# Delta rule on one core: the block inverse is merged from the 32x32 products that it needs, with its sign left negative

## Chip, cores and metric

The kernel runs on one core of one Trainium2 chip. The metric is the device time of one execution in microseconds. The kernel before took 1767.38 us (median of three runs, 1759.42 to 1767.98). The execution whose trace is read here took 1766.24 us, with a span of 1764.4 us from the program's first to its last instruction.

## The reference

The program is two transformer layers on a tensor of 4 x 512 x 256 in fp32: attention and experts, then a gated delta rule and experts, each with a residual and a layer norm behind it. The change lies in the gated delta rule, which has 12 heads with keys of 128 and values of 32:

```python
def step(S, inp):
    qt, kt, vt, gt, bt = inp
    S = S * jnp.exp(gt)
    delta = (vt - kt @ S) * bt
    S = S + kt[:, None] * delta[None, :]
    return (S, qt @ S)
```

It runs over 512 steps for each of the 4 sequences and 12 heads, with q and k from a projection, a short convolution over 4 steps, silu and an l2 norm.

## The kernel before

The kernel computes the recurrence in chunks of 128 tokens. One head has `TILES` = 16 tiles (4 sequences, `BATCH`, by 4 chunks, `CH`). In each chunk the deltas solve a triangular system whose matrix is the identity plus a strictly triangular 128x128 matrix A; the kernel inverts it once for each tile and then, chunk by chunk, multiplies by the inverse U. All of it lies in `layer1_delta_rule`, with one program for each engine: SP issues DMAs, PE multiplies, ACT and DVE evict and scale, POOL inverts small blocks.

Four steps make one inverse.

- *Spread* (`spread_blocks`, L1443 to L1450). The four 32x32 blocks on the diagonal of each of the 16 matrices `AT` are written to DRAM in four DMAs and read back so that each of the 64 blocks lies on one partition of `blk`.
- *Substitute* (`substitute`, POOL, L1845 to L1861). 60 steps of a product and a subtraction give minus the inverse of every block. Then two `tensor_scalar` change the sign: one writes the transposed block to `blkT` (L1860), one `blk` itself (L1861).
- *Gather* (`gather_blocks`, L1452 to L1469). SP sends `blkT` and `blk` to DRAM and reads them back as diagonal blocks, four DMAs into `L32` and four into `U32`.
- *Merge* (`level2_x`, `level2_l`, `level2_u`, `level3`, PE, L1591 to L1622). Level 2 joins 32x32 blocks to 64x64, level 3 joins these to 128x128. Level 2 multiplies whole 128x128 matrices through `times` (L1572): x = A L32, of which ACT cuts two blocks with a changed sign into `X2` (`keep_x2`), then l = U32 X2, to which DVE adds `L32` (`keep_l`, L1937). PE turns the sum, and ACT copies that as `U` (L1811). Level 3 multiplies 64x64 blocks (L1615, L1621), with ACT's cuts between (`cut`, L1777).

Every group of four tiles, one sequence, has a PSUM bank, `LB[b]`; the merge goes over the four banks in `ORDER`.

Work is ordered by hand. Each engine's program has `recur(n)`, the recurrence of head n with the projections and convolutions of head n + 2 between its chunks, and then `turn(n + 1, n + 2)`. In `turn`, PE transposes the keys of head n + 1 (`turn_keys`), correlates keys and queries of head n + 2 (`correlate`, eight pieces, each waiting for DVE's `weigh_keys` of an earlier one, L1924), and last merges the inverse of head n + 1. `recur` opens with a wait for the last cut of U (`u3_e`). ACT's `turn` scales the turned keys (`keep_keys`, L1790) and then evicts the merge. DVE's `turn` gates the output of head n, weighs the correlations, and ends with `keep_l`; its next `recur` opens with R (L1966) and the four scans of the decays (L1907). SP's queue for one round holds the weights, `gather_blocks(n + 1)`, half of the decays (`alpha`), `spread_blocks(n + 2)`, the other half, the store and the next values and gates, in this order.

Of the kernel before, what the change touches and what calls it, by code (L numbers as in the profile page):

```python
# [1336 lines left out]
def layer1_delta_rule(nc, d, carried, kept):  # L1337
# [8 lines left out]
    with ctx:  # L1346
# [6 lines left out]
        def sem(name):  # L1353
# [19 lines left out]
        U32, L32, X2 = (kept.wide[:].rearrange("p (n t c) -> p n t c", n=3, t=TILES)[:, n, :, :] for n in range(3))  # L1373
        U, L = sb("U", [P, TILES, P]), sb("L", [P, TILES, P])
# [17 lines left out]
         decayed, kk, attn, blk_out, blk_in, subst, turned_l, inverted, l_out, u_out, l_back, u_back, k_turned, k_ready, x2, x2_e,  # L1392
         l2, l2_e, u2, u2_e, x3, x3_e, u3, u3_e, from_k, from_q, r_ready, fs_ready, solved, eps_ready, added, s_ready, s_dec,
         o_ready, mean_ready, rms_ready, o_done, stored, cchain, nchain, rchain) = (sem(n) for n in (
            "consts", "proj", "scaled", "conved", "silued", "squared", "summed", "nsum_ready", "n_turned", "n_half",
            "n_ready", "pow_ready", "decayed", "kk", "attn", "blk_out", "blk_in", "subst", "turned_l", "inverted",
            "l_out", "u_out", "l_back", "u_back", "k_turned", "k_ready", "x2", "x2_e", "l2", "l2_e", "u2", "u2_e", "x3", "x3_e", "u3", "u3_e",
# [15 lines left out]
        ORDER = (0, 3, 1, 2)  # L1413
        block = ctx.enter_context(nc.Block())

        @block.sync
        def _(sp):
# [34 lines left out]
            def gather_blocks(n):  # L1452
                sp.wait_ge(turned_l, n + 1)
                sp.dma_start(l_blk.rearrange("j c s t -> (j c) (s t)"), blkT[:].rearrange("p s t -> p (s t)")).then_inc(l_out, 16)
                sp.wait_ge(inverted, n + 1)
                sp.dma_start(u_blk.rearrange("j c s t -> (j c) (s t)"), blk[:].rearrange("p s t -> p (s t)")).then_inc(u_out, 16)
                sp.wait_ge(l_out, 16 * n + 16)
                if n:
                    sp.wait_ge(l2_e, BATCH * n)
                else:  # L1460
                    sp.wait_ge(zeroed, 3)
                sp.sem_inc(sp_carrier)
                for j in range(NB):
                    r = slice(BLK * j, BLK * (j + 1))
                    sp.dma_start(L32[r, :, r], l_blk[j, :, :, :].rearrange("c s t -> s c t")).then_inc(l_back, 16)
                sp.wait_ge(u_out, 16 * n + 16)
                for j in range(NB):
                    r = slice(BLK * j, BLK * (j + 1))
                    sp.dma_start(U32[r, :, r], u_blk[j, :, :, :].rearrange("c s t -> s c t")).then_inc(u_back, 16)  # L1469
# [55 lines left out]
        def _(pe):  # L1525
# [44 lines left out]
            def times(b, left, right):  # L1570
                for c in range(CH):
                    last = nc.tensor.matmul(LB[b][:, c, :], left[:, b * CH + c, :], right[:, b * CH + c, :], start=True, stop=True)  # L1572
                return last

# [28 lines left out]
            def level2_u(n):  # L1603
                for i, b in enumerate(ORDER):
                    pe.wait_ge(l2_e, BATCH * n + i + 1)
                    for c in range(CH):
                        last = nc.tensor.transpose(LB[b][:, c, :], L[:, b * CH + c, :], ident[:])
                    last.then_inc(u2, 1)

            def level3(n):  # L1610
                for i, b in enumerate(ORDER):
                    pe.wait_ge(u2_e, BATCH * n + i + 1)
# [1217 lines left out]
```

## Time and profile before

| | before |
|---|---|
| median of the runs | 1767.38 us |
| profiled execution | 1766.24 us |
| its span | 1764.4 us |
| PE busy | 1472.0 us, 83% of the span |
| DVE busy | 1063.2 us, 60% |
| ACT busy | 667.4 us, 38% |
| POOL busy | 635.6 us, 36% |
| mean granted PE clock | 0.924 |
| instructions | 27832 |

The span is what the trace covers; the profiled execution's own time is 1.8 us longer. PE, DVE, ACT and POOL are the engines for matrix products, vectors, activations and general work; PEld is PE's weight load, which overlaps its products, and SPq is SP's queue of DMA issues. A busy share is an average over stages of different kinds, so it does not tell what bounds one stage; the rows further down are of single stretches. Granted clock 1.00 is 2.4 GHz, 0.5 is 1.2 GHz. An fp32 product of PE stands in the trace as two records.

### The profile page before, as it was taken

What the parts mean: (1) busy time and instruction counts of PE and PEld (TensorE: products, weight loads), DVE (VectorE), ACT (ScalarE), POOL (GpSimd) and SP (SyncE); (2) the same over time, 40 slices, a digit from 0 to 9 for tenths busy, and PEclk for the clock granted to TensorE, in tenths of its full rate; (3) what the DMA queues carried; (4) which work ended last, traced back from release to release, by engine and by line L of the source; (5) the groups of instructions that cost most, each with busy time, mean ns of one, the idle gap of its engine ahead of it and who ended that gap; (6) DMA issues with size and microseconds to landing.
All of it is one profiled execution on the core that took longest, in us unless ns stands there. A gap on an engine that the chain in (4) does not pass through costs nothing. (4 is left out here: it accounts for less than half of the span.)

```text
span 1764.4 us, 27832 instructions
## 1 busy us (share of the span) xinstructions
PE 1472.0 (83%) x10556; PEld 1004.1 (57%) x10556; DVE 1063.2 (60%) x2458; ACT 667.4 (38%) x1320; POOL 635.6 (36%) x1037
## 2 busy tenths in 40 slices
PE   5788988898699997675899999999999997687872
PEld 3455555555456654332666576666666686564661
DVE  4566767666324553676577777787777732346442
ACT  3354434343223213544445544545444522122112
POOL 3010101000000000018666866787667862101443
PEclk7799999999889998888899999999999976797996
DMA  2000000000022002231243234412442223511454
GB/s 65 1 1 1 13 25 1 9 17 2 14 83 77 24 24 72 99 71 29 62 84 65 37 69 84 84 39 48 85 84 50 40 38 72 165 48 43 98 129 130
DMA packets 222486, 96.38 MB, mean 55 GB/s; under 512 B 165865, under 2 KB 211090, under 8 KB 222354
## 3 DMA queue, kind: packets, MB, share of 16 engines
q1 hardware_dynamic: 216978, 82.02, 19.7%
q0 software_dynamic: 5376, 12.59, 2.8%
q8 instruction: 84, 1.38, 0.3%
q14 instruction: 48, 0.39, 0.1%
HBM read 62.89 MB, written 31.69 MB: 54 GB/s over the span
## 5 line engine op out<-in xcount | busy, mean ns | idle before, releaser
L1881 DVE SCALAR_TENSOR_TENSOR carried_x<-d_prep,k_cw,carried_x 128x511 f32<-128x511 f32 (+2 forms) x288 | 214.2, 746 | 23.9 <-ACT carried_x L1731 17.2
L1857 POOL TENSOR_TENSOR d_blk<-d_blk,k_small 64x30 f32<-64x30 f32 (+4 forms) x360 | 202.4, 562 | 28.2
L1535 PE MATMUL d_prep<-k_hT,k_w 128*128 128x512 f32 x384 | 188.3, 614 | 15.7 <-DVE carried_x L1881 5.3
L1853 POOL TENSOR_TENSOR k_small<-d_blk 64x30 f32<-64x30 f32 (+4 forms) x360 | 191.1, 531 | 27.3
L575 DVE TENSOR_REDUCE a_top<-a_turn 128x4 f32<-128x512 f32 (+3 forms) x240 | 148.7, 651 | 61.5 <-PE a_turn L239 47.6
L441 ACT ACTIVATE a_probs<-a_acc 128x896 f32<-128x896 f32 x128 | 116.2, 916 | 121.6 <-PE a_acc L278 90.9
L1566 PE MATMUL d_prep<-d_kq 128*128 128x256 f32 x384 | 101.2, 402 | 48.2 <-DVE d_AT L1924 25.8
L498 POOL TENSOR_SCALAR a_stack<-a_parts 128x64 bf16<-128x64 bf16 x128 | 29.2, 262 | 253.9 <-DVE a_parts L560 253.9
L1566 PEld LDWEIGHTS d_prep<-d_kq 128*128 128x128 f32 x384 | 67.4, 193 | 84.1 <-DVE d_AT L1924 38.3
L1731 ACT ACTIVATE carried_x<-d_prep,k_cw 128x512 f32<-128x512 f32 x96 | 65.9, 687 | 126.2 <-PE d_prep L1535 126.1
L1535 PEld LDWEIGHTS d_prep<-k_hT,k_w 128*128 128x128 f32 x384 | 68.0, 196 | 76.2 <-issue 52.9
L1777 ACT ACTIVATE k_wide<-d_rec 32x128 f32<-32x128 f32 (+1 forms) x144 | 42.9, 305 | 114.6 <-PE d_rec L1572 111.6
L971 DVE SCALAR_TENSOR_TENSOR f_y<-f_sum,f_gates,f_y 128x256 f32<-128x256 f32 x128 | 53.1, 477 | 52.7 <-PE f_sum L845 52.6
L238 PE MATMUL a_turn<-a_kS,a_qS 128*128 128x128 bf16 (+3 forms) x256 | 66.3, 317 | 16.2 <-DVE a_top L575 12.0
L845 PE MATMUL f_sum<-f_w,f_h 128*128 128x256 f32 x320 | 78.1, 383 | 0.2 <-DVE f_y L971 0.2
L830 PE MATMUL f_hid<-f_xT,f_w 128*128 128x512 f32 x160 | 77.7, 614 | 0.0
L845 PEld LDWEIGHTS f_sum<-f_w,f_h 128*128 128x128 f32 x320 | 59.7, 190 | 26.6 <-issue 20.8
L1572 PE MATMUL d_rec<-k_wide,d_AT 128*128 128x128 f32 x384 | 49.7, 293 | 25.3 <-DMA k_wide<-mid_l_blk 25.3
L1707 ACT ACTIVATE d_kq<-carried_x 128x512 f32<-128x512 f32 x96 | 60.4, 629 | 26.4 <-DVE carried_x L1881 23.9
L894 ACT ACTIVATE f_h<-f_hid,f_b 128x512 f32<-128x512 f32 x40 | 27.5, 687 | 102.2 <-PE f_hid L830 102.1
L1572 PEld LDWEIGHTS d_rec<-k_wide,d_AT 128*128 128x128 f32 x384 | 49.3, 209 | 26.6 <-DMA k_wide<-mid_l_blk 26.1
L1937 DVE TENSOR_TENSOR d_L<-d_rec,k_wide 128x512 f32<-128x512 f32 x48 | 33.2, 691 | 48.0 <-PE d_rec L1572 47.9
(353 smaller groups left out, 3331.2 us busy)
## 6 DMA issues: line engine op xcount, KB each, us to landing
d_alpha<-mid_alpha SPq DMA_DIRECT2D x48, 256.0 KB, 4.2
mid_x<-carried_x POOLq DMA_DIRECT2D x8, 512.0 KB, 3.4
carried_x<-mid_x SPq DMA_DIRECT2D x8, 512.0 KB, 3.9
mid_gate<-p_gate SPq DMA_DIRECT2D x4, 768.0 KB, 3.4
mid_v<-k_wide SPq DMA_DIRECT2D x4, 768.0 KB, 3.6
d_v_h<-mid_v SPq DMA_DIRECT2D x12, 256.0 KB, 6.6
d_gate_h<-mid_gate SPq DMA_DIRECT2D x12, 256.0 KB, 5.4
mid_a_blk<-d_AT SPq DMA_DIRECT2D x48, 64.0 KB, 2.5
```

Source lines behind the costliest of these rows:

```text
L238: nc.tensor.matmul(acc, q[:, i * P:(i + 1) * P], k[:, 0:w], start=True, stop=False)
L441: nc.scalar.activation(probs[:, G % 2, h % 4, u, :], AB[u][:].rearrange("p a t -> p (a t)")[:, 0:WIDE], ACT.Exp, scale=A_SCALE).then_inc(e ...
L575: nc.vector.tensor_reduce(dst, src, AX.X, ALU.max).then_inc(maxed, 1)
L830: last = nc.tensor.matmul(HB[unit % 2][:], w1[:, k, n, :], xT[:, b % 2, k, :], start=k == 0, stop=k == CK - 1)
L845: last = nc.tensor.matmul(YB[total_u % 2][:, t, :], h[:, (F_UNITS * b + n) % 4, t * P:(t + 1) * P], w2[:, n, :], start=n == chunks[0], sto ...
L1535: last = nc.tensor.matmul(PB[f % 2][:], w[:, n % 2, i, k, :], hT[:, k, b * T:(b + 1) * T], start=k == 0, stop=k == CK - 1)
L1566: last = nc.tensor.matmul(PB[f % 2][:, 2 * c * P:2 * (c + 1) * P], kq[:, n % KQ_BUFS, 0, b, t0:t0 + P], kq[:, n % KQ_BUFS, :, b, t0:t0 + P ...
L1572: last = nc.tensor.matmul(LB[b][:, c, :], left[:, b * CH + c, :], right[:, b * CH + c, :], start=True, stop=True)
L1731: nc.scalar.activation(conv[:, f % 2, :], PB[f % 2][:], ACT.Copy, scale=cw[:, n % 2, f % 2, TAPS - 1:TAPS]).then_inc(scaled, 1)
L1853: nc.gpsimd.tensor_tensor(pr, blk[:, 0:t, t:t + 1].broadcast_to([lanes, t, m]), blk[:, t:t + 1, t + 1:BLK].broadcast_to([lanes, t, m]), AL ...
L1857: nc.gpsimd.tensor_tensor(blk[:, 0:t, t + 1:BLK], blk[:, 0:t, t + 1:BLK], pr, ALU.subtract).then_inc(subst, 1)
L1881: ins = nc.vector.scalar_tensor_tensor(dst, PB[f % 2][:, 0:T - j], cw[:, n % 2, f % 2, TAPS - 1 - j:TAPS - j], dst, ALU.mult, ALU.add)
```

## The change

Level 2 multiplies only the 32x32 tiles that it needs, two for x, one for l and two for u in each of the 16 matrices; u is now a product of its own and no longer the transpose of L. POOL's two sign changes are gone: the blocks stay negative, `blkT` is written by ACT (`turn_blocks`), and the minus goes into the operand order of R. `U32`, `L32` and the separate `U` and `L` become one pair, into which blocks return in seven DMAs instead of eight: two of L and two of U first, then three more that level 3 alone reads.

```diff
-        U32, L32, X2 = (kept.wide[:].rearrange("p (n t c) -> p n t c", n=3, t=TILES)[:, n, :, :] for n in range(3))
-        U, L = sb("U", [P, TILES, P]), sb("L", [P, TILES, P])
+        U, L, X2 = (kept.wide[:].rearrange("p (n t c) -> p n t c", n=3, t=TILES)[:, n, :, :] for n in range(3))
...
             def gather_blocks(n):
+                sp.wait_ge(subst, STEPS * (n + 1))
+                sp.dma_start(u_blk.rearrange("j c s t -> (j c) (s t)"), blk[:].rearrange("p s t -> p (s t)")).then_inc(u_out, 16)
                 sp.wait_ge(turned_l, n + 1)
                 sp.dma_start(l_blk.rearrange("j c s t -> (j c) (s t)"), blkT[:].rearrange("p s t -> p (s t)")).then_inc(l_out, 16)
-                sp.wait_ge(inverted, n + 1)
-                sp.dma_start(u_blk.rearrange("j c s t -> (j c) (s t)"), blk[:].rearrange("p s t -> p (s t)")).then_inc(u_out, 16)
+                if n:
+                    sp.wait_ge(solved, CH * n)
+                else:
+                    sp.wait_ge(zeroed, 2)
+
+                def back(tile, blocks, j, done):
+                    sp.dma_start(tile[q4[j], :, q4[j]], blocks[j, :, :, :].rearrange("c s t -> s c t")).then_inc(done, 16)
+
                 sp.wait_ge(l_out, 16 * n + 16)
...
+                back(L, l_blk, 0, l_back)
+                back(L, l_blk, 2, l_back)
                 sp.wait_ge(u_out, 16 * n + 16)
...
+                back(U, u_blk, 1, u_back)
+                back(U, u_blk, 3, u_back)
+                back(L, l_blk, 1, rest_back)
+                back(U, u_blk, 2, rest_back)
+                back(U, u_blk, 0, rest_back)
...
             def level2_x(n, i):
+                b = ORDER[i]
                 if i == 0:
-                    pe.wait_ge(l_back, 16 * NB * (n + 1))
+                    pe.wait_ge(l_back, 32 * (n + 1))
                 pe.wait_ge(k_ready, BATCH * n + i + 1)
-                times(ORDER[i], AT[:, n % 2, :, :], L32).then_inc(x2, 1)
-
-            def level2_l(n, i):
+                for c in range(CH):
+                    for j in (0, 2):
+                        last = nc.tensor.matmul(LB[b][q4[j + 1], c, q4[j]], AT[q4[j], n % 2, b * CH + c, q4[j + 1]], L[q4[j], b * CH + c, q4[j]], start=True, stop=True)
+                last.then_inc(x2, 1)
+
+            def level2_lu(n, i):
+                b = ORDER[i]
                 if i == 0:
-                    pe.wait_ge(u_back, 16 * NB * (n + 1))
+                    pe.wait_ge(u_back, 32 * (n + 1))
                 pe.wait_ge(x2_e, BATCH * n + i + 1)
-                times(ORDER[i], U32, X2).then_inc(l2, 1)
-
-            def level2_u(n):
+                pe.sem_inc(carrier)
+                for c in range(CH):
+                    last = nc.tensor.matmul(LB[b][q4[1], c, q4[0]], U[q4[1], b * CH + c, q4[1]], X2[q4[1], b * CH + c, q4[0]], start=True, stop=True)
+                last.then_inc(l2, 1)
+                for c in range(CH):
+                    for j in (0, 2):
+                        last = nc.tensor.matmul(LB[b][q4[j], c, q4[j + 1]], X2[q4[j + 1], b * CH + c, q4[j]], U[q4[j + 1], b * CH + c, q4[j + 1]], start=True, stop=True)
+                last.then_inc(u2, 1)
+
+            def level3(n):
+                pe.wait_ge(rest_back, 48 * (n + 1))
                 for i, b in enumerate(ORDER):
                     pe.wait_ge(l2_e, BATCH * n + i + 1)
...
+                    pe.wait_ge(u2_low, BATCH * n + i + 1)
...
+            def turn_blocks(n):
+                act.wait_ge(subst, STEPS * (n + 1))
+                if n:
+                    act.wait_ge(l_out, 16 * n)
+                nc.scalar.activation(blkT[:].rearrange("p t s -> p s t"), blk[:], ACT.Copy).then_inc(turned_l, 1)
...
                     for i in range(BATCH):
+                        if i == BATCH - 1:
+                            turn_blocks(m)
                         keep_keys(m, i)
...
-                        nc.scalar.activation(U[:, rows[b], :], LB[b][:], ACT.Copy).then_inc(u2_e, 1)
+                        cut(U[:, rows[b], :], LB[b], q4[0], q4[1], u2_e)
...
-                nc.gpsimd.tensor_scalar(blkT[:].rearrange("p t s -> p s t"), blk[:], -1.0, 0.0, ALU.mult, ALU.add).then_inc(turned_l, 1)
-                nc.gpsimd.tensor_scalar(blk[:], blk[:], -1.0, 0.0, ALU.mult, ALU.add).then_inc(inverted, 1)
...
             def keep_l(n, i):
                 b = ORDER[i]
                 dve.wait_ge(l2, BATCH * n + i + 1)
-                nc.vector.tensor_tensor(L[:, rows[b], :], LB[b][:], L32[:, rows[b], :], ALU.add).then_inc(l2_e, 1)
+                nc.vector.tensor_copy(L[q4[1], rows[b], q4[0]], LB[b][q4[1], :, q4[0]]).then_inc(l2_e, 1)
+                dve.wait_ge(u2, BATCH * n + i + 1)
+                nc.vector.tensor_copy(U[q4[2], rows[b], q4[3]], LB[b][q4[2], :, q4[3]]).then_inc(u2_low, 1)
...
-                        nc.vector.tensor_tensor(R[:], r_src, R[:], ALU.subtract).then_inc(r_ready, 1)
+                        nc.vector.tensor_tensor(R[:], R[:], r_src, ALU.subtract).then_inc(r_ready, 1)
...
-                        nc.vector.tensor_copy(R[:], r_src).then_inc(r_ready, 1)
+                        nc.vector.tensor_scalar(R[:], r_src, -1.0, None, ALU.mult).then_inc(r_ready, 1)
```

## Rows read from the trace of the kernel before

**Rows 1.** Busy by stretch: us, PE, PEld, DVE, ACT, POOL, clock, DMA share, GB/s.

```profile
829.00:842.00 13.00, 0.00 (x0) 0.00 (x0) 0.69 (x1) 0.00 (x0) 9.83 (x15) 0.59 0.31 60
1131.00:1138.00 7.00, 7.00 (x65) 7.00 (x64) 4.31 (x9) 2.15 (x8) 0.00 (x0) 1.00 0.59 150
1430.00:1455.00 25.00, 23.47 (x146) 19.05 (x146) 7.04 (x21) 1.94 (x7) 22.03 (x38) 0.54 0.00 1
```

**Rows 2.** Timeline (start, us, instruction), PE's first product of the merge, heads 1, 10.

```profile
902.44 1.72 PE L1572 MATMUL d_rec<-k_wide,d_AT 128*128 128x128 f32 x14
...
1416.43 1.84 PE L1572 MATMUL d_rec<-k_wide,d_AT 128*128 128x128 f32 x15
```

**Rows 3.** Timeline, 1130 to 1188 us, one merge on PE and what follows.

```profile
1130.81 3.73 PE L1572 MATMUL d_rec<-k_wide,d_AT 128*128 128x128 f32 x32
...
1131.89 0.55 ACT L1777 ACTIVATE k_wide<-d_rec 32x128 f32<-32x128 f32 x2 [6.22 <-PE d_rec L1572]
...
1134.38 3.74 PE L1572 MATMUL d_rec<-k_wide 128*128 128x128 f32 x32
...
1137.95 1.91 PE L1607 MATMUL d_rec<-carried_ident,d_L 128*128 128x128 f32 x16
...
1139.79 1.90 PE L1615 MATMUL d_rec<-d_L,d_AT 64*64 64x64 f32 x29
...
1142.30 1.66 ACT L1777 ACTIVATE d_U<-d_rec 64x256 f32<-64x256 f32 x4
...
1144.02 1.98 PE L1535 MATMUL d_prep<-k_hT,k_w 128*128 128x512 f32 x4 [0.47 <-ACT d_U L1777]
...
1149.35 0.43 PE L1691 MATMUL d_rec<-d_qkT,d_eps 128*32 128x128 f32 x8
...
1187.75 1.50 PE L1572 MATMUL d_rec<-k_wide,d_AT 128*128 128x128 f32 x12
```

**Rows 4.** Timeline, 1119 to 1143 us, the blocks on POOL, SP, ACT and DVE.

```profile
1119.15 0.28 POOL L1857 TENSOR_TENSOR d_blk<-d_blk,k_small 64x58 f32<-64x58 f32 x1
...
1120.64 2.00 POOL L1860 TENSOR_SCALAR carried_x<-d_blk 64x1024 f32<-64x1024 f32 x1
...
1121.45 4.22 ACT L1790 ACTIVATE d_k_tok<-d_rec,k_decays 128x128 f32<-128x128 f32 x16
...
1125.63 1.94 SPq L1465 DMA_DIRECT2D k_wide<-mid_l_blk  x4
...
1129.75 0.96 SPq L1441 DMA_DIRECT2D d_alpha<-mid_alpha  x2
...
1131.97 1.95 SPq L1447 DMA_DIRECT2D mid_a_blk<-d_AT  x4
...
1138.89 4.63 DVE L1907 TENSOR_TENSOR_SCAN d_alpha<-d_alpha,k_diag 128x512 f32<-128x512 f32 x4
1139.38 0.15 POOL L1849 MEMSET d_blk<- 64x32 f32 x1 [10.07 <-DMA d_blk<-mid_a_blk]
...
1142.52 1.10 POOL L1857 TENSOR_TENSOR d_blk<-d_blk,k_small 64x58 f32<-64x58 f32 x1
```

**Rows 5.** The page's costliest groups, substitution and DVE's sum (busy, mean ns, idle before).

```profile
L1857 POOL TENSOR_TENSOR d_blk<-d_blk,k_small 64x30 f32<-64x30 f32 (+4 forms) x360 | 202.4, 562 | 28.2
...
L1853 POOL TENSOR_TENSOR k_small<-d_blk 64x30 f32<-64x30 f32 (+4 forms) x360 | 191.1, 531 | 27.3
...
L1937 DVE TENSOR_TENSOR d_L<-d_rec,k_wide 128x512 f32<-128x512 f32 x48 | 33.2, 691 | 48.0 <-PE d_rec L1572 47.9
```

**Rows 6.** Line 1713 on ACT (ns min/median/max, first and last start).

```profile
L1713 ACT ACTIVATE carried_x<-d_kq x48: 1056/1057/1059, 758.7 to 1404.3; 128x1024 f32<-128x1024 f32 x48
```

**Rows 7.** Line 1465, SP's fetches of L's blocks, from issue to landing.

```profile
DMA to landing us min/median/max: 1.9/2.2/3.0
```

**Rows 8.** Timeline, the merge's first products in heads 0 and 11.

```profile
842.71 6.52 PE L1572 MATMUL d_rec<-k_wide,d_AT 128*128 128x128 f32 x32 [15.10 <-DMA k_wide<-mid_l_blk]
...
1468.83 5.82 PE L1572 MATMUL d_rec<-k_wide,d_AT 128*128 128x128 f32 x32 [10.21 <-DMA k_wide<-mid_l_blk]
```

More of the change, by code:

```diff
@@ L1413, in layer1_delta_rule @@
         ORDER = (0, 3, 1, 2)
+        STEPS = 2 * (BLK - 2) + 1
+        q4 = [slice(BLK * j, BLK * (j + 1)) for j in range(NB)]
         block = ctx.enter_context(nc.Block())
@@ L1568, in correlate @@
                 last.then_inc(kk, 1)
[L1570 to L1573, printed above, removed]
             def turn_out(n, c):
@@ L1618, in level3 @@
                     pe.wait_ge(x3_e, BATCH * n + i + 1)
+                    pe.wait_ge(u2_e, BATCH * n + i + 1)
                     pe.sem_inc(carrier)
@@ L1642, in turn @@
                     for i in range(BATCH):
-                        level2_l(m, i)
-                    level2_u(m)
+                        level2_lu(m, i)
                     level3(m)
@@ L1773, in prepare, with cut @@
                     convolve(n, f)
-            def cut(dst, src, r, c, done=None, sign=1.0):
-                ins = nc.scalar.activation(dst[r, :, c], src[r, :, c], ACT.Copy, scale=sign)
+            def cut(dst, src, r, c, done=None):
+                ins = nc.scalar.activation(dst[r, :, c], src[r, :, c], ACT.Copy)
                 if done:
                     ins.then_inc(done, 1)
-            q4 = [slice(32 * j, 32 * (j + 1)) for j in range(4)]
             lo, hi = slice(0, H), slice(H, P)
@@ L1795, in keep_x2 @@
                 act.wait_ge(x2, BATCH * n + i + 1)
-                if n == 0 and i == 0:
-                    act.wait_ge(zeroed, 3)
-                cut(X2[:, rows[b], :], LB[b], q4[1], q4[0], sign=-1.0)
-                cut(X2[:, rows[b], :], LB[b], q4[3], q4[2], x2_e, sign=-1.0)
+                cut(X2[:, rows[b], :], LB[b], q4[1], q4[0])
+                cut(X2[:, rows[b], :], LB[b], q4[3], q4[2], x2_e)
+            def turn_blocks(n):
[3 more added lines that the diff above has]
+                nc.scalar.activation(blkT[:].rearrange("p t s -> p s t"), blk[:], ACT.Copy).then_inc(turned_l, 1)
             def turn(m, q):
@@ L1810, in turn @@
                         act.wait_ge(u2, BATCH * m + i + 1)
-                        nc.scalar.activation(U[:, rows[b], :], LB[b][:], ACT.Copy).then_inc(u2_e, 1)
+                        cut(U[:, rows[b], :], LB[b], q4[0], q4[1], u2_e)
                     for i, b in enumerate(ORDER):
                         act.wait_ge(x3, BATCH * m + i + 1)
-                        cut(X3[:, rows[b], :], LB[b], hi, lo, x3_e, sign=-1.0)
+                        cut(X3[:, rows[b], :], LB[b], hi, lo, x3_e)
                     for i, b in enumerate(ORDER):
@@ L1833, in _ @@
             pool.wait_ge(kept.alpha_out, 16)
-            for m in (U32, L32, X2):
+            for m in (U, L):
                 nc.gpsimd.memset(m, 0.0).then_inc(zeroed, 1)
@@ L1846, in substitute @@
                 pool.wait_ge(blk_in, 16 * n + 16)
-                steps, lanes = 2 * (BLK - 2) + 1, NB * TILES
-                done = steps * n + 1
+                lanes, done = NB * TILES, STEPS * n + 1
                 nc.gpsimd.memset(blk[:].rearrange("p s t -> p (s t)")[:, 0:BLK * BLK:BLK + 1], -1.0).then_inc(subst, 1)
@@ L1858, in substitute @@
                     done += 1
-                    pool.wait_ge(subst, done)
-                nc.gpsimd.tensor_scalar(blkT[:].rearrange("p t s -> p s t"), blk[:], -1.0, 0.0, ALU.mult, ALU.add).then_inc(turned_l, 1)
-                nc.gpsimd.tensor_scalar(blk[:], blk[:], -1.0, 0.0, ALU.mult, ALU.add).then_inc(inverted, 1)
+                    if t > 1:
+                        pool.wait_ge(subst, done)
             raise_norms(0)
```

24 lines of the change are left out of this document (4 added, 20 removed).

## The prediction

> **What bounds the kernel now.** I read the slices of the page first: by the digits of POOL, which inverts blocks there, the delta rule lies between about 750 and 1510 us of a span of 1764.4. The table of busy time by stretch comes next [rows 1]: where a head's inverse is merged, PE works the whole stretch, 7.00 us of 7.00, at full granted clock, and the other engines do not. The timeline then gives the rhythm: the first product of the merge starts at 902.44 for head 1 and at 1416.43 for head 10 [rows 2], nine intervals of 57.11 us. One of them, from 1130.81 to 1187.75, is read in detail [rows 3]. PE runs the level-2 products x (1130.81) and l (1134.38), the transposes (1137.95) and level 3 (from 1139.79); the last cut of U on ACT ends at 1142.30 + 1.66 = 1143.96, and PE, which waited for it, opens the recurrence at 1144.02. So the merge takes M = 13.15 us, all on PE's path, and from 1143.96 to the next merge PE needs 43.8 us for recurrence, key transposes and correlations.
>
> A second loop runs beside it, that of the 32x32 diagonal blocks [rows 4]: SP spreads them at 1131.97, POOL starts at 1139.38 (7.4 later), inverts by substitution, copies the transposed block (1120.64, 2.00 us in the head before), SP sends that out and may fetch it 1125.63 - 1122.64 = 3.0 later; eight fetches and two loads of alpha end at 1129.75 + 0.96 = 1130.71, and only then is SP free for the next spread. The substitution is (202.4 + 28.2 + 191.1 + 27.3) / 12 = 37.4 us a head on the page [rows 5]. 7.4 + 37.4 + 2.1 + 3.0 + 5.1 = 55.0: two microseconds short of 57.1. PE sets the pace, but a faster merge soon meets the blocks. A price for both is therefore needed.
>
> **The change part by part.** *PE, level 2.* Before, 32 records for x, 32 for l, 16 transposes: 1139.79 - 1130.81 = 8.98 us [rows 3]. After, each fp32 product is still two records, but of 32x32 tiles: x 4·4·2·2 = 64 records, l 32, u 64. No such record is in the trace. A 128-wide record costs (3.73 - 0.28) / 31 = 0.111 us, a 64x64 one (1.90 - 0.22) / 28 = 0.060 [rows 3], so cost halves with the width and I take 0.030. Upper bound 0.060, no gain below 64. Lower bound: eight records of 128 columns on four column tiles take 0.43 us together [rows 3], 0.054 each; a quarter of the columns makes 0.013. At 0.030, x is 1.9 us and l with u 2.9; with 0.1 for a semaphore level 3 starts after 4.9 us.
>
> *The evictions.* ACT cuts X2 in 0.55 us per batch [rows 3], and x needs 0.48, so ACT hands over about as fast as PE makes them. DVE now makes two copies of 32x128 where an add of 128x512 took 0.69 [rows 5]; anywhere between 0.2 and 0.69 for one, they lie beside the 0.72 us of l and u per batch if one is under 0.36, and I take 0.28 by the number of elements over a fixed part. Above that DVE adds up to 4·(1.38 - 0.72) = 2.6 us. ACT's copy of all of U becomes a cut of one block; nothing waits for that before the second half of level 3. DVE's added wait for u has only the first R and the scans behind it, PE's for the last fetches only level 3. Level 3 itself keeps its tiles: 1143.96 - 1139.79 = 4.17 us. So M becomes 4.9 + 4.2 = 9.1.
>
> One rule pulls the other way. *TensorE: Matmul & The Clock Gate*, Part 3, in the Trainium skill, says that products on different row and column tiles run at the same time; x and u come in pairs on such tiles, and M would be 7.6, with ACT's four cuts as the limit. But *TensorEngine Tiling (Array Packing)*, Gotcha 1: PSUM Pressure, also of the Trainium skill, says that row tiles can't reach one PSUM bank together, and a pair here writes one bank; by that the records come one after another. The overlap in [rows 3] is of column tiles only and decides nothing between the two; the sum would be 1712 us by the first and stays by the second.
>
> *Blocks to L.* POOL's two negations go: 2.00 us off the path of L, and the second off that of U. The turn of L is now ACT's, 1024 elements on 64 partitions; the nearest ACT row, a square of 128x1024, takes 1.06 [rows 6]. POOL paid 2.00 for the same scattered write, so 1.06 to 2.0; I take 1.06, ACT's own row. But it stands in ACT's queue behind three of four groups of keys: 1121.45 + 3/4 · 4.22 = 1124.6, 6.2 us ahead of the merge, while the substitution was over at 1120.6 [rows 4]. Behind it on ACT are the fourth keys and the X2 cuts, which need L anyway. L then goes out at 1125.7, may be fetched at 1128.7, and the merge waits for two fetches instead of four: one more issue of 0.49, then a landing of 2.2 (1.9 to 3.0) [rows 7], 1131.4. PE would be there at 1130.8. The merge thus begins 0.65 late, and the PE loop is 43.8 + 0.65 + 9.1 = 53.5 us a head.
>
> *SP.* Seven fetches (3.4 us) and alpha (0.96) after the landing put the next spread 1.65 us behind the start of the merge; it was 1131.97 - 1130.81 = 1.16. SP's added wait for the last solve of the recurrence is over by then, as PE issues that ahead of the key transposes and all correlations; behind it in SP's queue are the fetches alone. The block loop becomes 7.4 + 37.4 + 1.15 + 3.0 + 4.4 = 53.4, a tie. Its largest term should shrink: DVE's four scans, 4.63 us from 1138.89, stretch POOL's steps (64x58 took 0.28 at 1119.15, 1.10 at 1142.52 under a scan) [rows 4]; in the new order DVE is through them about when POOL starts, worth 0.8 us a step for two to four steps. So the PE loop, at 53.5, holds.
>
> *U and R.* U's blocks need no turn, leave at once and land a microsecond behind L, before l asks for them; the last three fetches land 2.5 to 3 us after the merge starts, level 3 asks at 4.9. The sign moves into one operand order and one product by -1 on DVE: nothing, under the scans that follow; if that cover went, under 0.1 us a head.
>
> **The sum.** Against the profiled execution, 1766.24 us, 1.8 outside the span; the median shown is 1767.38. Nine intervals: 9 · (57.11 - 53.5) = 32. Head 0: PE waits for L until 842.71 and works at the lower clock level, its x taking 6.52 for 3.73 [rows 8]; ACT's turn for POOL's and two fetches fewer give 0.8 + 1.0, the merge falls from 16.0 to about 11.2 (x at the lower level is 3.8), and 0.65 is lost: 6. Head 11 waits for its blocks alike: 1.4 between merges 10 and 11, 4 in the merge, whose x takes 5.82 now. 43 in all: 1723 by the profiled execution, 1724 beside the median. Records at half the price (M 7.6, ACT's cuts then the limit) give 1712; a landing of 3.0 and a turn of 1.5 on ACT, 1.24 us an interval, give 1735. That is the forecast's own range, 1711 to 1735.
>
> **The rivals.** *The hand-over eats more.* ACT's scattered write costs 2.0 and landings 3.0: 0.94 + 0.8 more in each interval, 55.3, and 9 · 1.8 + 9 = 25 gained: 1742. For it: neither is seen here, and SP, ACT and POOL tie within a microsecond, so the latest of three sets each head. Against: ACT runs other writes at about a nanosecond an element.
>
> *The clock.* Before the merge PE would idle 0.65 us and then run thin products. In the last recurrences, 1430 to 1455, PE was busy 23.47 us of 25 with small products at a mean granted 0.54, and idle time alone also led to the lower level (829 to 842, 0.59) [rows 1]; but level 3, on quarter tiles, kept 1.00 in ten heads. If level 3 falls to 1.2 GHz in each head, its 3.7 us double: interval 57.2, nothing gained in nine heads, 8 at the ends: 1759, no change. *TensorE: Matmul & The Clock Gate* in the Trainium skill, HAM oscillation, tells of such falls where PE waits between bursts; this trace agrees for the long waits of [rows 8] alone.
>
> *The other side: thin records.* If a 32x32 record costs no less than a 64x64 one, 0.060, x takes 3.8 and l with u 5.8, M is 13.9 and the interval 58.4: 9 · 1.3 lost, about 1 more at the ends: 1780, slower. It decides above (13.15 - 0.65 - 4.3) / 160 = 0.051 us a record. For it: the issue of 160 records where 80 were. Against: the four column tiles were issued far closer than that.
>
> **How the numbers follow.** Forecast 0.62, hand-over 0.20, clock without gain 0.08, thin records or a clock that stays low longer 0.08; the last 0.02 lies below 1711. Faster by over 0.5% (under 1758.5; less than that a measurement can't tell from no change) is 0.84, within 0.08, slower 0.08. The range takes in the first two cases and part of the third: 1708 to 1752.
>
> **What would show it.** Interval between merges 53 to 54 us; x about 2 us for 64 records; M near 9; PE waiting under 1 us for the fetch of L; POOL's copies gone and its substitution near 36; clock 1.00 through the heads. Wrong if records stand 0.05 us or more apart, if the wait for L or for ACT's turn reaches 2 us, or if the clock falls inside the heads.

## The result

| | before | after |
|---|---|---|
| median of the runs | 1766.89 us | 1786.34 us |
| profiled execution | 1766.24 us | 1792.44 us |
| its span | 1764.4 us | 1790.4 us |
| interval between merges, heads 1 to 10 | 57.11 us | 60.68 us |
| granted PE clock, 860 to 1420 us | 1.00 | 0.87 |
| DVE's wait for alpha, all heads | 1.8 us | 61.5 us |

The changed kernel is 1.3% slower: the ratio of its time to that of before is 1.0133 (95% interval 1.0113 to 1.0154; it is formed over the single runs, not from the medians). Forecast were 1724 us, with 0.08 on slower. The two profiled executions differ by 26.0 us of span. By the first products of the merges, the nine intervals from head 1 to head 10 cost 9 · 3.57 = 32.1 us more, and the two ends give 6 back, where 11 were forecast.

One head of after, in the timeline (start, us, instruction; in brackets the idle time before it and what ended it), answers to [rows 3] and [rows 4]:

```profile
1129.01 3.19 ACT L1797 ACTIVATE d_k_tok<-d_rec,k_decays 128x128 f32<-128x128 f32 x12
1132.00 2.01 ACT L1810 ACTIVATE carried_x<-d_blk 64x1024 f32<-64x1024 f32 x1
1134.04 0.45 SPq L1457 DMA_DIRECT2D mid_l_blk<-carried_x  x1
1136.98 0.87 SPq L1464 DMA_DIRECT2D k_wide<-mid_l_blk  x2
1139.95 1.20 PE L1599 MATMUL d_rec<-k_wide,d_AT 32*32 32x32 f32 x64 [1.74 <-DMA k_wide<-mid_l_blk]
1142.21 0.29 DVE L1950 COPY k_wide<-d_rec 32x128 f32<-32x128 f32 x1
1143.58 2.21 SPq L1448 DMA_DIRECT2D mid_a_blk<-d_AT  x4
1144.10 3.33 PE L1623 MATMUL d_rec<-k_wide,d_AT 64*64 64x64 f32 x29 [0.40 <-DVE k_wide L1948]
1145.96 2.34 DVE L1918 TENSOR_TENSOR_SCAN d_alpha<-d_alpha,k_diag 128x512 f32<-128x512 f32 x2 [1.30 <-DMA d_alpha<-mid_alpha]
1149.00 1.06 SPq L1442 DMA_DIRECT2D d_alpha<-mid_alpha  x2
1150.82 0.38 ACT L1785 ACTIVATE k_wide<-d_rec 64x256 f32<-64x256 f32 x1 [0.48 <-PE d_rec L1630]
1151.25 3.78 PE L1541 MATMUL d_prep<-k_hT,k_w 128*128 128x512 f32 x4 [0.47 <-ACT k_wide L1785]
1153.83 2.45 DVE L1918 TENSOR_TENSOR_SCAN d_alpha<-d_alpha,k_diag 128x512 f32<-128x512 f32 x2 [5.53 <-DMA d_alpha<-mid_alpha]
1154.83 1.75 PE L1683 MATMUL d_rec<-d_R,k_wide 128*128 128x32 f32 x8
...
1160.83 0.42 PE L1699 MATMUL d_rec<-d_qkT,d_eps 128*32 128x128 f32 x8
...
1200.64 1.20 PE L1599 MATMUL d_rec<-k_wide,d_AT 32*32 32x32 f32 x64 [1.55 <-DMA k_wide<-mid_l_blk]
```

Level 2 is as fast as hoped: x takes 1.20 us for 64 records, and level 3 starts 4.15 us after x. But level 3's first half then takes 3.33 us for the 29 records that took 1.90 in [rows 3], and the two products that open the recurrence 3.78 for 1.98. The last cut of U ends at 1150.82 + 0.38 = 1151.20: M is 11.25 us. From there to the product with `qkT` and eps it takes 1160.83 - 1151.20 = 9.63 us; before, 1149.35 - 1143.96 = 5.39 [rows 3]. The merge thus gives 1.90 us, the start of the recurrence loses 4.24, and PE waits 1.55 for the next L: 3.89 lost, where this interval is 60.69 for 56.94, 3.75 longer.

The table of busy time by stretch (us, then PE, PEld, DVE, ACT, POOL, granted clock, DMA share, GB/s) tells why, for the stages of that head:

```profile
1131.90:1139.90 8.00, 5.98 (x24) 4.14 (x24) 6.55 (x22) 3.00 (x7) 2.06 (x1) 1.00 0.35 63
1139.95:1144.10 4.15, 3.44 (x161) 3.15 (x161) 2.56 (x8) 3.00 (x12) 0.00 (x0) 0.85 0.42 74
1144.10:1151.20 7.10, 6.69 (x64) 6.50 (x64) 2.86 (x4) 3.02 (x8) 0.00 (x0) 0.50 0.61 149
1151.25:1160.00 8.75, 8.75 (x18) 4.64 (x18) 4.90 (x6) 0.69 (x1) 7.01 (x15) 0.51 0.98 171
1160.00:1199.00 39.00, 35.56 (x232) 22.94 (x230) 30.37 (x72) 22.26 (x45) 31.12 (x49) 1.00 0.07 15
```

Near the end of level 2 the granted clock goes from 2.4 to 1.2 GHz, and it stays there through level 3 and the first step of the recurrence; then it is back. Before, the merge ran at 1.00 [rows 1]. PE's busy share gives no hint of it: in level 3 and behind it PE is busy nearly all the time, at half speed.

The page's groups (busy, mean ns of one, idle before and what ended it) show the same over the whole span. The projection's records take 705 ns on average, 614 before, and two waits have grown, DVE's scans for alpha and POOL's start for its blocks:

```profile
L1541 PE MATMUL d_prep<-k_hT,k_w 128*128 128x512 f32 x384 | 220.6, 705 | 15.9 <-DVE carried_x L1892 5.2
...
L1918 DVE TENSOR_TENSOR_SCAN d_alpha<-d_alpha,k_diag 128x512 f32<-128x512 f32 x48 | 58.6, 1262 | 61.6 <-DMA d_alpha<-mid_alpha 61.5
...
L1861 POOL MEMSET d_blk<- 64x32 f32 x12 | 1.8, 148 | 200.0 <-DMA d_blk<-mid_a_blk 200.0
```

So three suspects stood: the clock (and whether the thin tiles of level 2 or the wait for L ahead of them sets it off), ACT's late turn, and alpha's loads. POOL's longer idle time is the other side of a slower loop. In the expectations, where theories have letters, A is that the thin tiles bring the clock down, B that the wait for L does, C that the clock is beside the point and the later L costs the time, D that level 3 and the opening of the recurrence bring it down, E that the late scans do.

### The profile page after: what moved, and what is told of

Same layout as the page of the kernel before. It is cut to its first block and busy times, and to the rows that moved or that the text cites. A ratio compares the mean times of both kernels' runs of the same rounds, so it can differ in the third digit from the quotient of the medians.

```text
span 1790.4 us, 29833 instructions
## 1 busy us (share of the span) xinstructions
PE 1475.2 (82%) x11516; PEld 984.2 (55%) x11516; DVE 1057.3 (59%) x2506; ACT 674.7 (38%) x1332; POOL 588.4 (33%) x1012
## 5 line engine op out<-in xcount | busy, mean ns | idle before, releaser
L1541 PE MATMUL d_prep<-k_hT,k_w 128*128 128x512 f32 x384 | 220.6, 705 | 15.9 <-DVE carried_x L1892 5.2
L1869 POOL TENSOR_TENSOR d_blk<-d_blk,k_small 64x30 f32<-64x30 f32 (+4 forms) x360 | 197.2, 548 | 28.2
L1865 POOL TENSOR_TENSOR k_small<-d_blk 64x30 f32<-64x30 f32 (+4 forms) x360 | 185.8, 516 | 27.3
L1541 PEld LDWEIGHTS d_prep<-k_hT,k_w 128*128 128x128 f32 x384 | 77.3, 223 | 87.4 <-issue 62.9
L1785 ACT ACTIVATE k_wide<-d_rec 32x128 f32<-32x128 f32 (+1 forms) x240 | 72.7, 311 | 119.8 <-PE d_rec L1599 67.2
L1918 DVE TENSOR_TENSOR_SCAN d_alpha<-d_alpha,k_diag 128x512 f32<-128x512 f32 x48 | 58.6, 1262 | 61.6 <-DMA d_alpha<-mid_alpha 61.5
L971 DVE SCALAR_TENSOR_TENSOR f_y<-f_sum,f_gates,f_y 128x256 f32<-128x256 f32 x128 | 53.1, 477 | 52.7 <-PE f_sum L845 52.6
L1683 PEld LDWEIGHTS d_rec<-d_R,k_wide 128*128 128x128 f32 x384 | 62.2, 241 | 20.2 <-issue 18.9
```

Source lines behind the costliest of these rows:

```text
L1541: last = nc.tensor.matmul(PB[f % 2][:], w[:, n % 2, i, k, :], hT[:, k, b * T:(b + 1) * T], start=k == 0, stop=k == CK - 1)
L1785: ins = nc.scalar.activation(dst[r, :, c], src[r, :, c], ACT.Copy)
L1865: nc.gpsimd.tensor_tensor(pr, blk[:, 0:t, t:t + 1].broadcast_to([lanes, t, m]), blk[:, t:t + 1, t + 1:BLK].broadcast_to([lanes, t, m]), AL ...
L1869: nc.gpsimd.tensor_tensor(blk[:, 0:t, t + 1:BLK], blk[:, 0:t, t + 1:BLK], pr, ALU.subtract).then_inc(subst, 1)
```

## Experiments

Each comes with the ratio of its time to that of before on the same chip. "Interval" is the mean over the nine from head 1 to head 10, "clock" the mean granted clock from 860 to 1420 us.

| run | ratio (95%) | median us | interval us | clock |
|---|---|---|---|---|
| after | 1.0133 (1.0113 to 1.0154) | 1786.34 | 60.68 | 0.87 |
| fill_wait | 1.0109 (1.0073 to 1.0145) | 1781.68 | 60.24 | 0.88 |
| fill_merge | 1.0278 (1.0245 to 1.0311) | 1809.96 | 61.34 | 0.89 |
| old_merge | 1.0246 (1.0218 to 1.0274) | 1803.34 | 61.42 | 0.97 |
| turn_first | 1.0039 (1.0011 to 1.0067) | 1766.83 | 57.84 | 0.90 |
| first_fill | 1.0051 (1.0025 to 1.0077) | 1771.66 | 57.70 | 0.95 |
| first_early | 1.0022 (1.0001 to 1.0043) | 1767.99 | 57.90 | 0.92 |
| before_early | 1.0081 (1.0058 to 1.0103) | 1776.92 | 58.90 | 0.97 |
| alpha_two | 1.0072 (1.0040 to 1.0103) | 1778.16 | 59.59 | 0.88 |
| first_alpha | 0.9884 (0.9852 to 0.9915) | 1748.83 | 55.67 | 0.92 |
| first_early_alpha | 0.9863 (0.9839 to 0.9886) | 1745.77 | 55.42 | 0.92 |
| three_early | 0.9917 (0.9895 to 0.9939) | 1750.08 | 55.53 | 0.94 |

**fill_wait.** Two products of the full array (128x128 by 128x512), whose result nobody reads, fill PE's wait for L.

```diff
+                for _ in range(times):
+                    nc.tensor.matmul(NB_[:], ident[:], diag[:], start=True, stop=True)
...
+                    fill(m, 2)
                     for i in range(BATCH):
                         level2_x(m, i)
```

> The changed kernel with two dense 128x128x512 fp32 products of no use on PE (1.72 us) between the last correlation and the first x product of each head, where PE waited about 1.7 us for L; their result is not read. Theory A, level 2 on 32x32 tiles is itself too thin to keep the granted clock: it still falls in most heads, interval between merges 59 to 61 us, 1775 to 1788 us. Theory B, the wait for L ahead of it brings the clock down: it stays at 1.00, interval about 54, 1720 to 1730 us. Theory C, the clock is beside the point and the later hand-over of L costs the time: no change, 1786.

Over all heads PE's wait for L fell from 43.0 us to 21.2, of which head 0 has 12.4 and head 11 7.9; between them one wait of 0.9 is left. The clock still fell in each of the nine heads, 3 to 5 us after x began, and the interval stayed at 60.24. So the clock falls without a wait for L too: B alone isn't the cause. The time alone can't tell A from C here, as A's range (1775 to 1788) and C's 1786 both agree with the four runs (1776 to 1792).

**fill_merge.** The same two products, one behind x and one behind l and u.

```diff
                         level2_x(m, i)
+                    fill(m, 1)
                     for i in range(BATCH):
                         level2_lu(m, i)
+                    fill(m, 1)
                     level3(m)
```

> The changed kernel with one such dense product (0.86 us) behind the x products and one behind the l and u products of each head; the wait for L stays. Theory A: the clock holds in most heads, the merge takes 8.3 + 1 to 1.7, interval 55 to 56 us, 1735 to 1748 us. Theory B: the clock falls as before, interval 61 to 62, 1786 to 1800 us. Theory C: the merge only gets longer, 1786 to 1800 us.

The time is far outside A's range: 1.0278. But the heads are of two kinds. In five the clock fell 0.8 to 1.8 us after x began and stayed low for 17 to 21 us. In four it held through the whole merge, as A had it, and fell only in the recurrence, 17 to 18 us after x began; shortly before, PE waits 1.6 to 2.2 us for DVE's eps, which stands behind the late scans. One of the four, by stretch (the merge, up to the fall, the fall):

```profile
1028.60:1037.50 8.90, 8.46 (x228) 6.73 (x228) 5.70 (x13) 6.21 (x20) 0.00 (x0) 1.00 0.66 122
1037.50:1046.50 9.00, 6.03 (x32) 3.46 (x32) 5.02 (x7) 1.54 (x3) 5.07 (x11) 1.00 0.94 180
1046.50:1053.40 6.90, 6.85 (x26) 4.23 (x26) 3.43 (x8) 1.39 (x4) 6.04 (x12) 0.51 0.17 32
```

Even these four took 60.1 to 60.6 us, as the wait for L stood, the products added their own time, and PE was busy for only 6.03 us of the 9.00 behind the merge. Two such products can thus hold the clock through the merge; in five heads it had fallen within x or right behind it, and the waits for L ahead of x (1.3 to 1.7 us in all nine) don't tell the two kinds apart.

**old_merge.** The merge of before, with the hand-over of after: ACT's turn behind three groups of keys, the blocks negative, the minus in R.

```diff
-                nc.gpsimd.tensor_scalar(blkT[:].rearrange("p t s -> p s t"), blk[:], -1.0, 0.0, ALU.mult, ALU.add).then_inc(turned_l, 1)
-                nc.gpsimd.tensor_scalar(blk[:], blk[:], -1.0, 0.0, ALU.mult, ALU.add).then_inc(inverted, 1)
...
+                        if i == BATCH - 1:
+                            turn_blocks(m)
                         keep_keys(m, i)
```

> The kernel before with the new hand-over alone: POOL's two sign changes gone, ACT turns the blocks behind three groups of keys, R with its sign changed; the merge keeps its 128x128 products and transposes and all eight fetches. L lands 2.6 us after PE is ready (37.6 + 2.0 + 3.0 + 3.75 after the last cut of U, against 43.8). Theory A: clock 1.00 through the heads, interval 13.15 + 46.4 = 59.5 us, 1785 to 1795 us. Theory B: the wait brings the clock down here too, interval 63 or more, over 1820 us. Theory C: 59.5, as A.

The timeline and the stretch of the same product:

```profile
1075.10 2.03 ACT L1806 ACTIVATE carried_x<-d_blk 64x1024 f32<-64x1024 f32 x1
...
1084.54 5.46 PE L1573 MATMUL d_rec<-k_wide,d_AT 128*128 128x128 f32 x32 [3.24 <-DMA k_wide<-mid_l_blk]
```

```profile
1084.54:1088.30 3.76, 3.76 (x19) 3.76 (x20) 0.00 (x0) 0.83 (x4) 0.00 (x0) 0.56 0.91 173
1088.40:1120.00 31.60, 31.08 (x253) 22.72 (x252) 22.71 (x39) 16.00 (x34) 22.35 (x38) 1.00 0.35 66
```

The hand-over alone costs 4.3 us in each interval (61.42 for 57.11, between A's 59.5 and B's 63): PE waits 3.24 us for L, and x, which took 3.73 us in [rows 3], takes 5.46. The clock falls at the start of x in each of the nine heads. So a wait for L also brings the clock down, against the pure theory A; but with dense products behind it the clock is back within the same level 2, while in after it is lower until the second step of the recurrence. So neither theory alone covers both kernels.

**turn_first.** After, with ACT's turn ahead of all four groups of keys.

```diff
+                    turn_blocks(m)
                     for i in range(BATCH):
-                        if i == BATCH - 1:
-                            turn_blocks(m)
                         keep_keys(m, i)
```

> The changed kernel with ACT's turn of the blocks ahead of all four groups of keys instead of behind three. L lands 3 us sooner and PE waits for it no more. Theory A: the clock still falls in most heads, only the wait goes: interval 59 us, 1765 to 1775 us. Theory B: no wait, no fall: merge 8.3, interval 52 to 54, 1712 to 1730 us. Theory C: as B, since the wait was all that cost time.

Two moved lines take 2.8 us off the interval. L is there 1.5 us ahead of x (landed at 1074.68, x at 1076.20), and yet the clock falls in each head. By stretch (x, l and u; level 3; the opening of the recurrence), with PE busy and at 1.00 right ahead of it:

```profile
1071.80:1076.20 4.40, 4.06 (x18) 2.71 (x17) 3.68 (x13) 1.17 (x5) 0.21 (x1) 1.00 0.56 88
1076.20:1079.60 3.40, 3.34 (x161) 3.05 (x160) 3.24 (x10) 2.76 (x11) 0.00 (x0) 1.00 0.82 205
1079.60:1085.40 5.80, 5.34 (x70) 5.05 (x64) 3.86 (x8) 3.29 (x9) 0.06 (x1) 0.68 0.62 133
1085.40:1088.78 3.38, 3.38 (x5) 1.51 (x5) 1.66 (x2) 0.00 (x0) 2.91 (x8) 0.53 0.84 162
```

The fall comes some 2.1 us into level 3 (by its mean of 0.68), behind a level 2 in which PE counts as busy for 3.34 us of 3.40, all of it records of 32x32 tiles. That fits the thin tiles, and there is no wait; whether those of level 2 are to blame or level 3 itself (D), the next run asks. *TensorE: Matmul & The Clock Gate*, A second HAM failure mode, in the Trainium skill, tells of falls that come from many small gaps between groups of products and not from one long wait; this stretch agrees in that there is no long wait, while such gaps don't show in it, as PE counts as busy; the falls of old_merge are of the other kind.

**first_fill.** turn_first with a useless dense product behind x and one in the middle of l and u.

```diff
                         level2_x(m, i)
+                    fill(m, 1)
                     for i in range(BATCH):
                         level2_lu(m, i)
+                        if i == 1:
+                            fill(m, 1)
```

> The changed kernel with ACT's turn first and one dense product of no use (0.86 us) behind the x products and one between the second and third batch of l and u; no wait for L is left, and level 2 is no longer thin throughout. Theory A (thin level 2 brings the clock down, whatever came before): the clock holds at 1.00 in most heads, merge 9 to 10 us, interval 54 to 56 us, 1725 to 1745 us. Rival D, level 3 and the first part of the recurrence are what the clock falls on and the filling is no cure: the clock falls in each head as with the turn first alone, interval 59 or more, 1770 to 1785 us.

The clock rose to 0.95, and in eight of the nine heads it held through the merge, with level 3 as it was: dense products among the thin ones of level 2 do hold it, and level 3 alone (D) doesn't bring it down. The interval, 57.70, still missed A's 54 to 56. The products cost their own time (the two heads without a fall took 54.7 and 55.2 us), and in six heads the fall moved into the recurrence, 16 to 19 us after x began, where PE waits 1.4 to 2.4 us for DVE's eps behind the scans.

**first_early.** turn_first, and in place of the useless products the two that open the recurrence, the next head's first projection.

```diff
                         level2_x(m, i)
+                    if ahead:
+                        project(m + 2, 0, (0,))
                     for i in range(BATCH):
                         level2_lu(m, i)
+                        if i == 1 and ahead:
+                            project(m + 2, 0, (1,))
...
-                    if ahead:
+                    if ahead and c:
                         project(n + 2, 2 * c)
```

> The changed kernel with ACT's turn first and, in place of filling, useful work: the first projection of the recurrence (two dense products, 0.86 us each) is issued inside level 2, one behind x and one between the second and third batch of l and u, and the recurrence opens with its first solve. Theory A: the clock holds, the merge takes 9 to 10 us, the recurrence is up to 1.9 us shorter; the block loop (spread, substitution, turn, two DMAs) sets 53.5 to 55 us, 1718 to 1740 us. Rival D: the clock falls in each head, interval 57 or more, 1750 to 1770 us.

No gain: 57.90, in D's range and not A's. In eight of the nine heads a fall begins 15.6 to 17.1 us after x. The timeline shows what is late instead, and what it does to PE:

```profile
1030.26 2.42 DVE L1924 TENSOR_TENSOR_SCAN d_alpha<-d_alpha,k_diag 128x512 f32<-128x512 f32 x2 [3.10 <-DMA d_alpha<-mid_alpha]
...
1033.06 1.08 PE L1701 MATMUL d_rec<-d_eps,d_k_tok 128*128 128x32 f32 x8 [2.17 <-DVE d_eps L1989]
```

DVE's scans stand ahead of eps in its queue and wait 3.10 us for alpha, eps is 2.2 us late for PE, and two microseconds on, from 1035.09, the clock is at 1.2 GHz.

**before_early.** The control: before, with the same projection between x and l.

```diff
                         level2_x(m, i)
+                    if ahead:
+                        project(m + 2, 0)
                     for i in range(BATCH):
                         level2_l(m, i)
```

> The kernel before with the same first projection moved into the merge, between x and l. PE runs the same products in another order, so what it gains is the gap ahead of the recurrence (0.5 us) and a first solve that comes earlier: interval 56 to 57, 1755 to 1765 us by every theory. If it came near the kernel with the turn first, the move and not the thin merge would be what gains there.

Slower, against what I expected. Of the nine heads three kept the upper level and took 57.0 us, as before. Three fell at the opening of the recurrence, which now starts with products of 32 columns, and took 58.4 to 62.9; PE waits there no longer than before (0.47 us for the last cut). Three fell just ahead of the next merge, where PE waited 2.7 us for DVE's `weigh_keys`, and took 59.1 to 60.4; the other six waited 1.5 to 1.8 there, and before up to 2.2 without a fall. Dense work taken from one place leaves that place thinner, also in the old kernel. Why DVE was later in three heads stays open.

**alpha_two.** After, with two buffers for alpha, loaded one head earlier. The separate `U` and `L`, which are gone, held twice what the second buffer takes (2 · 16 · 128 numbers in each partition against 4 · 512).

```diff
-        alpha = sb("alpha", [P, BATCH, T])
+        alpha = sb("alpha", [P, 2, BATCH, T])
...
-                if n + 3 < D_H:
-                    load_decays(n + 3, range(2, BATCH))
+                if n + 4 < D_H:
+                    load_decays(n + 4)
```

> The changed kernel with two buffers for alpha: SP loads the decays of a head one head earlier, behind the spread, so that DVE's scans, which stand ahead of the first eps of the recurrence, never wait for them (they waited 61.5 us in all in the changed kernel, 0 before). Theory A (thin level 2 and the wait for L bring the clock down, the recurrence runs slow): the clock still falls at each merge, solve and scans ended together there, so the interval stays at 60 to 61 us, 1778 to 1790 us. Theory E (the late scans keep PE idle at the head of the recurrence and that brings the clock down): no falls, interval about 55, under 1745 us.

The scans wait for nothing now, the interval is 1.1 us shorter, the clock still falls in each merge. Alpha is a part of the loss, by itself the smaller one.

**first_alpha** and **first_early_alpha.** The turn first with two alpha buffers, then these with the early projection as well (diffs as above).

> ACT's turn first and two buffers for alpha; level 2 stays thin. Theory A: the clock still falls at each merge, interval 57 to 58.5 us, 1752 to 1768 us. Theory E: no falls, interval 53 to 54 us, 1718 to 1730 us.

> ACT's turn first, the first projection inside level 2, and two buffers for alpha: neither is level 2 thin throughout, nor do the scans wait. Theory A with E (each of the two brings the clock down by itself): clock 1.00 through the heads, interval 51 to 54 us, 1695 to 1725 us. If it falls all the same: interval 56 or more, over 1750 us, and a third place is to be found.

Both beat before, by 1.2% and 1.4%, and their intervals overlap, so the early projection isn't shown to add anything. Both also lie between the ranges of the theories, as some heads fell and others didn't. In first_alpha the nine intervals by stretch, four of them here, give the price of the clock, since each holds the same 472 records of PE:

```profile
1016.52:1071.01 54.49, 50.45 (x472) 34.34 (x472) 42.94 (x95) 29.14 (x66) 36.38 (x63) 0.94 0.36 68
...
1125.32:1177.96 52.64, 47.25 (x472) 32.12 (x471) 43.31 (x99) 29.09 (x66) 37.36 (x63) 1.00 0.34 67
...
1234.15:1287.76 53.61, 47.35 (x472) 32.16 (x471) 44.12 (x100) 28.97 (x66) 37.80 (x63) 1.00 0.34 67
...
1344.24:1401.93 57.69, 53.62 (x472) 36.22 (x471) 41.95 (x95) 29.00 (x66) 36.69 (x63) 0.88 0.24 41
```

At 1.00 an interval is 52.6 to 53.6 us, at 0.94 54.5, at 0.88 57.7, and PE's busy time grows from 47.3 to 53.6 for the same work. The two at 1.00 hold a wait for L at their end besides, 1.25 and 2.22 us; without it both take 51.4, and the other two, which have none, are 3.1 and 6.3 us longer for 6.8 and 13.7 us at the lower level, 0.46 us for each. The heads of after compare alike, with 471 records:

```profile
961.61:1018.84 57.23, 51.85 (x471) 35.52 (x472) 42.29 (x95) 28.98 (x66) 38.04 (x63) 0.91 0.33 64
...
1139.95:1200.64 60.69, 54.52 (x471) 37.23 (x472) 42.33 (x94) 28.97 (x66) 38.13 (x63) 0.86 0.31 60
```

A straight line through after's nine intervals, against the time that each spent at the lower level (16.3 us on average), is 53.6 us plus 0.43 us for each microsecond there. That is a rough price, as waits vary along with it: the same line gives 0.33 in first_alpha and 0.61 in turn_first. In first_early_alpha a head that kept the upper level and the next one, which fell for 20 us, show it once more:

```profile
1066.00:1119.00 53.00, 47.05 (x471) 31.59 (x471) 41.33 (x94) 29.17 (x66) 38.55 (x63) 1.00 0.33 68
1119.00:1179.50 60.50, 56.18 (x471) 37.98 (x471) 41.15 (x91) 29.19 (x66) 38.62 (x63) 0.83 0.34 64
```

Which heads fall isn't settled: in the first of these two PE had waited 2.5 us for L at its start and the clock held; in first_alpha five of nine heads fell with L in place and alpha early, and two alike did not.

Five of first_early_alpha's nine intervals take 52.9 to 53.1 us, each with PE waiting 0.25 to 1.7 us for L at its end, and two of them hold a short fall that costs nothing. There the loop of the blocks sets the pace and no longer PE, near the 53.4 that the prediction gave for that loop.

**three_early.** To close the rest of PE's gap at L, the next projection cut in four: its first half ahead of x, the second behind x, half of the second product in the middle of l and u.

```diff
+                    if ahead:
+                        project(m + 2, 0, (0,))
                     for i in range(BATCH):
                         level2_x(m, i)
                     if ahead:
-                        project(m + 2, 0, (0,))
+                        project(m + 2, 0, (1,))
                     for i in range(BATCH):
                         level2_lu(m, i)
                         if i == 1 and ahead:
-                            project(m + 2, 0, (1,))
+                            project(m + 2, 1, (0,))
```

> This is first_early_alpha with the two products of the next projection placed differently: the first half of the first one runs ahead of x, where PE waited up to 1.8 us for L; its second half behind x; the first half of the second one in the middle of l and u; the rest of it in the recurrence as before. The same work, so at one clock level the interval between merges is as it was, 53.0 us. If the interval of 60 us in single heads of first_early_alpha came from PE standing still for L and then running thin tiles (thin tiles theory), PE is no longer idle there and the granted clock stays at the upper level through the heads, mean interval 53 to 53.5, total 1745.8 - 9*2 = about 1727 us (1720 to 1735). If the falls come from something else in the head (say the recurrence's own small products), the clock falls in as many heads as in first_early_alpha and the total stays at 1742 or above; a wait of the early projection for DVE's products of the keys would show as PE waiting for attn and a later x, some 0.5 us a head, 1750.

The long falls went (none is above 10.3 us, where first_early_alpha had 20 and 30), but no head was free of one, and the interval stayed, far from the 53 to 53.5 that the thin-tiles theory gave. What is left begins 10.5 to 15.1 us after x, behind the opening of the recurrence (9.1 us after x), where the projection was taken out; that this is the reason isn't shown. The timeline ahead of a merge:

```profile
1068.13 0.68 DVE L1947 TENSOR_TENSOR d_v_h<-d_v_h,d_norm 128x512 f32<-128x512 f32 x1
...
1068.37 1.10 PE L1540 MATMUL d_prep<-k_hT,k_w 128*128 128x512 f32 x2 [1.13 <-DVE d_AT L1941]
...
1069.39 1.20 PE L1599 MATMUL d_rec<-k_wide,d_AT 32*32 32x32 f32 x64
```

The side expectation came true: the projection waits until DVE has read the keys of the head before, 1.13 us, and x, whose L landed at 1066.27, starts 3.1 us later. So PE now pays with its order too.

## Why the prediction was wrong

- **Records: right on one tile, half of that in pairs.** 0.030 us was the estimate. The records of l, all on one tile, do start 0.030 us apart: in after the first five, from 1141.45, take 0.31 us, and one alone 0.19. Those of x come in pairs on two tiles that write one bank; the two of a pair start 7 ns apart, and over all (1.20 - 0.19) / 63 makes 0.016 us, the lower part of my range (0.013 to 0.060). *TensorEngine Tiling (Array Packing)*, Gotcha 1, of the Trainium skill, by which row tiles can't reach one bank together, isn't borne out in the start times here; Part 3 of *TensorE: Matmul & The Clock Gate* is.
- **M at one clock: right mechanism, oversized.** Level 2 takes 4.15 us (4.9 forecast). In first_alpha's head 5, at the upper level, x starts at 1125.32 and level 3 at 1128.94 (1.87 us for 29 records); the last product of U ends at 1132.67, and with a cut's 0.5 us M is 7.8. I gave 7.6 as the sum by overlapping records and stayed at 9.1.
- **DVE's copies, U without a turn, the sign: right.** The copies take 0.28 and 0.29 us (0.28 forecast), PE waits for U's fetches twice in all, 0.7 and 0.3 us; R's product by -1 (0.23 us) stands ahead of scans that wait anyway.
- **ACT's turn: mis-sized, and its place.** 2.01 us where I took 1.06, the upper end of the bounds, as POOL's own 2.00 for the same scattered write had said [rows 4]. I argued that ACT's copies run at a nanosecond an element; that row was a contiguous one. It also started 5.0 us after the substitution ended (1132.00 for 1127.00), the keys in front of it. PE waited 1.74 us for L, not 0.65. old_merge prices the hand-over at 4.3 us an interval in the old merge, turn_first its place at 2.8 in the new one.
- **The clock: the failed step.** My sum went at 1.00 throughout. The rival had the mechanism, thin products after a wait, but I put 0.08 on it and charged level 3 alone (3.7 us); a clock that stays low longer shared another 0.08 with thin records and had no price. The argument against it was that level 3 had kept 1.00 in ten heads; that level 3 stood behind 8 us of full-width work in level 2, which is what the change removes. Charged with the recurrence's first step too (4.24 us more), the rival would have come out slower than before, as the run did. Moreover [rows 1] held the warning, 23.47 us of 25 busy at 0.54 in the late recurrences.
- **SP and alpha: the step that was left out.** I priced the next spread's delay for the blocks and wrote that DVE would be through the scans when POOL starts. In after POOL starts at 1151.97 and the second scans at 1153.83, since SP issues their alpha at 1149.00, behind the spread and the fetch of the blocks. In before that issue came 5.4 us after x (1136.18), here 9.1. In [rows 4] all four scans ran in one stretch from 1138.89, behind DVE's adds for L, which covered their loads; the cheaper copies took that cover away. Taking the wait away gives 1.1 us an interval in after (alpha_two), but 2.2 with the turn first (57.84 to 55.67) and 2.5 with the early projection (57.90 to 55.42): there PE idles behind it, and the falls at 15.6 to 17.1 us after x in first_early are gone in first_early_alpha.
- **The interval without the clock: met, in part by luck.** Forecast 53.5; the heads of first_alpha at 1.00 take 52.6 and 53.6, with the turn and alpha mended. But M is 1.3 us under its forecast there, and the wait for L 1.25 and 2.22 for 0.65; the rest of the loop, 52.64 - 7.8 - 1.25 = 43.6, is as forecast (43.8).

In sum, by the head shown, of the 7.2 us by which after's interval misses 53.5, M gives 11.25 - 9.1 = 2.15, the wait for L about 1 and the opening of the recurrence most of the rest; the first is the clock's (7.8 at the upper level), and so is the larger part of the last, where PE's own records doubled.

## What to carry to other kernels

Count what a change does to PE's density, not only to its time: work cut to its needed tiles can take half the time and bring the clock down for what follows. Dense work among the thin products held the clock through the merge here (first_fill), but its time, or the hole that it left at its old place, cost what it gave; so price both. What beat before was to hand L over sooner and to load alpha earlier, both together. When an eviction is shortened, list what stood behind it in the same queue: the next instruction's load may have been hidden by it. Price a copy by a row with the same access pattern, even if that row is on another engine.

## What the runs showed of the hardware

- 64 records of 32x32 tiles, in pairs on two tiles, took 1.20 us, 0.016 us from one to the next; on one tile it was 0.030, against 0.060 for 64x64 and 0.111 for 128 wide [rows 3].
- ACT's copy with a transposing write, 64x1024 fp32, took 2.01 us, as long as POOL's 2.00 [rows 4]; the contiguous one 1.06 for twice the partitions.
- PE busy for 3.34 us of 3.40 with 32x32 records at 1.00, and for some 2.1 us more with 64x64 ones, was followed by 1.2 GHz, with no wait of a microsecond in them or in the 4 us ahead (turn_first). Busy time in the trace isn't what keeps the clock up.
- In the heads of first_alpha shown, with the same records, each microsecond at the lower level lengthened the interval by 0.46 us once the waits for L were taken off.
